# Six multiplies of the identity by itself between the second and the third scores product

### Which function is being tuned?

```python
x = _layernorm(x + attn(x))     # 32 query heads of 8, 8 key and value heads
x = _layernorm(x + xattn(x, ctx_2048))
x = _layernorm(x + ffn(x))

def attn(x):
    Q, K, V = x @ Wq.T + bq, x @ Wk.T + bk, x @ Wv.T + bv
    Q, K = rope(Q, K)
    w = softmax(Q @ K.T / sqrt(8))
    return (w @ V) @ Wo.T + bo
```

### What was edited?

Six products of the 128 x 128 identity by itself, in f32, go into the first 128 columns of `bank_y`, ahead of the third scores product. Nothing reads them.

```diff
     def tensor(pe):
+        def keep_busy(times):
+            pe.wait_ge(qkv_used, 1)
+            for _ in range(times):
+                pe.matmul(bank_y[:, 0:P], ident[:], ident[:], start=True, stop=True)
+
...
         for r in range(3):
             turn_stack(0, r)
         for n in range(3):
+            if n == 2:
+                keep_busy(6)
             scores(0, n)
         pe.wait_ge(zeroed, 6)
         for b in range(NB):
```

### What did one profiled run look like?

How to read it: one execution, slowest core, us unless ns; L and a number is a source line. 1 busy time by engine, 2 the same in 40 slices (tenths; PEclk the granted TensorE clock), 3 DMA queues, 4 the chain that set the end, 5 groups by cost and what they waited for, 6 DMA issues and landing times.

```text
span 296.4 us, 4915 instructions; the slowest of 8 cores (294.3 to 296.4 us)
## 1 busy us (share of the span) xinstructions
PE 242.1 (82%) x1552; PEld 206.6 (70%) x1552; DVE 205.4 (69%) x600; ACT 181.3 (61%) x505; POOL 156.3 (53%) x178
## 2 busy tenths in 40 slices
PE   3779988573898879897998756499898999999991
PEld 1357545262777758786786643398898999999991
DVE  1657885889666798898989888665544655555554
ACT  1278785245778968878797844066654666656620
POOL 3290001448437674867556313138865888788722
PEclk9958999759589999999999995559999999999998
DMA  4438300209880507353100401217645376561001
GB/s 101 126 142 222 63 2 0 71 25 255 231 277 1 212 2 243 131 195 53 21 0 0 73 1 53 59 49 197 181 156 158 97 187 192 165 174 48 0 2 37
DMA packets 11148, 31.13 MB, mean 105 GB/s; under 512 B 2545, under 2 KB 4338, under 8 KB 10482
## 3 DMA queue, kind: packets, MB, share of 16 engines
q1 hardware_dynamic: 9280, 19.53, 22.6%
q0 software_dynamic: 1296, 11.01, 13.2%
q10 hardware_dynamic: 546, 0.27, 0.4%
HBM read 32.65 MB, written 0.26 MB: 111 GB/s over the span
## 4 chain that ended last, share of the span: by engine, by line
PE 50%; DVE 26%; ACT 10%; POOL 8%; issue 4%; DMA 1%; POOLq 0%; ACTq 0%; DVEq 0%
PE bank L1487 7%; PE bank L1488 7%; PE bank L1489 7%; POOL sb_b_probs L839 3%; ACT sb_probs L264 3%; PE bank L1504 3%; PE bank L1113 3%; PE bank L1506 3%; PE bank L1505 3%; PE bank L1128 3%; DVE sb_b_st L950 3%; ACT sb_b_probs L910 2%; DVE sb_b_magic L631 2%; PE bank L1138 2%; PE bank L1121 2%
## 5 line engine op out<-in xcount | busy, mean ns | idle before, releaser
L1281 POOL TENSOR_TENSOR sb_e_wl<-sb_e_raw,sb_e_wh 128x768 fp32r<-128x768 f32 x37 | 68.7, 1864 | 24.8 <-ACT sb_e_wh L1297 24.8
L1487 PE MATMUL bank<-sb_x_h,sb_e_wh 128*128 128x256 f32 x160 | 46.1, 288 | 0.0
L1488 PE MATMUL bank<-sb_x_h,sb_e_wl 128*128 128x256 f32 x160 | 45.8, 287 | 0.0
L1489 PE MATMUL bank<-sb_x_l,sb_e_wh 128*128 128x256 f32 x160 | 45.7, 286 | 0.0
L1335 ACT ACTIVATE sb_e_hid_h<-bank 128x256 fp32r<-128x256 f32 x40 | 15.4, 385 | 33.4 <-DVE bank L1429 31.1
L1297 ACT ACTIVATE sb_e_wh<-sb_e_raw 128x768 fp32r<-128x768 f32 x40 | 33.7, 844 | 0.0
L1487 PEld LDWEIGHTS bank<-sb_x_h,sb_e_wh 128*128 128x128 f32 x160 | 31.3, 196 | 0.0
L1488 PEld LDWEIGHTS bank<-sb_x_h,sb_e_wl 128*128 128x128 f32 x160 | 31.3, 195 | 0.0
L1489 PEld LDWEIGHTS bank<-sb_x_l,sb_e_wh 128*128 128x128 f32 x160 | 31.3, 195 | 0.0
L839 POOL TENSOR_TENSOR sb_b_probs<-sb_b_probs,sb_b_precip 128x512 f32<-128x512 f32 x16 | 19.7, 1229 | 20.8 <-DVE sb_b_precip L973 20.8
L1431 DVE TENSOR_TENSOR sb_e_hid_l<-bank,sb_e_hid_h 128x256 fp32r<-128x256 f32 x40 | 17.0, 425 | 19.5 <-ACT sb_e_hid_h L1335 19.5
(11 more groups left out here) (193 smaller groups left out, 671.3 us busy)
## 6 DMA issues: line engine op xcount, KB each, us to landing
sb_e_raw<-w_tiles SPq DMA_DIRECT2D x40, 384.0 KB, 3.9
sb_w<-w_pairs POOLq DMA_DIRECT2D x4, 1536.0 KB, 8.4
sb_sel<-sel POOLq DMA_DIRECT2D x1, 2560.0 KB, 11.9
sb_wc_raw<-wc_pairs SPq DMA_DIRECT2D x4, 512.0 KB, 5.4
sb_wp<-wproj_pairs POOLq DMA_DIRECT2D x4, 512.0 KB, 8.6
sb_xT<-xT SPq DMA_DIRECT2D x1, 256.0 KB, 3.7
sb_w_o<-w_oT SPq DMA_DIRECT2D x1, 256.0 KB, 3.5
sb_xres<-x SPq DMA_DIRECT2D x1, 256.0 KB, 4.7
```

The costliest lines, as they stand in the source:

```text
L1281: pool.tensor_tensor(w_l[k][:], e.raw[t % RAWS][:], w_h[k][:].bitcast(F32), ALU.subtract).then_inc(w_ready, 1)
L1487: pe.matmul(bank[:, 0:NT], w_h[k][:, col], e.x_h[:, c, :], start=(c == 0), stop=False)
L1488: pe.matmul(bank[:, 0:NT], w_l[k][:, col], e.x_h[:, c, :], start=False, stop=False)
L1489: mm = pe.matmul(bank[:, 0:NT], w_h[k][:, col], e.x_l[:, c, :], start=False, stop=(c == KC - 1))
```

### How long did it take before?

| what | value |
| --- | --- |
| median of 3 runs | 298.61 us |
| the profiled execution, own time | 298.17 us |
| its span on the slowest core (core 4) | 296.4 us |
| spans of the eight cores | 294.3 to 296.4 us |
| mean granted TensorE clock of the cores | 0.911 to 0.927 |
| PE busy | 242.1 us (82%) |
| DVE busy | 205.4 us (69%) |
| ACT busy | 181.3 us (61%) |
| chain that ended last, by engine | PE 50%, DVE 26%, ACT 10%, POOL 8% |
| chain within 12 to 27 us, by line | ACT L264 21.4%, DVE L407 15.9%, PE L516 15.7%, PE L524 11.6% |

### What happened to the run time?

Run time stayed within half a per cent, down by 0.3%.

With the six multiplies the kernel takes 297.23 us (median of 15 runs) against 298.43 us before (15 runs). The ratio is 0.997 with a 95% interval of 0.9957 to 0.9982: faster by 0.3%, some 0.9 us, where 299.2 us was forecast.

The account below looks back on a forecast made before the run. The prediction took a ring of waits between TensorE, VectorE and ScalarE to bound the attention's head. Plus 1 to 1.5 us overrun, minus 0.5 us back, gave near plus 0.7 us: 299.2 us, range 297.0 to 301.2.

Parts of the forecast that it names:

- the gap behind the second scores product: TensorE idle 1.53 us between second and third scores products, ended by ScalarE's first exponentials; the six multiplies go there.
- the steps: Head of the attention: TensorE's score products and transposes on the chain; two steps could give back at most 1.6 us.
- price: Cost of the six multiplies on TensorE, as twelve instructions: 3.4 us or, at full clock, 1.7 us.
- the multiplies start at half clock: In TensorE's gap: granted clock falls inside 14 to 16 us, back only inside 24 to 26 us.
- the sum: Whole change: plus 1 to 1.5 us for the multiplies, minus 0.5 us given back, near plus 0.7 us.
- The forecast overrun: Multiplies outlast the 1.53 us gap by 1.9 us at low clock, about 1 us if it rises; summed as 1 to 1.5.
- The early products: Four TensorE instructions early in the run, given as 320 columns, 2.87 us, full granted clock; used to scale the price.
- what comes back: Head of the attention: TensorE without a hole, clock perhaps rising sooner; at most 1.6 us, counted as 0.5 us.
- What the forecast described: At the head: multiplies start at half clock and overrun the gap; an earlier clock rise gives back 0.5 us.
- The faster case that the forecast named: Clock rises during the multiplies, they overrun by little, both steps run at full clock: about 297.2 us.
- the clock is full behind 26 us either way: Rest of the kernel after 26 us: full clock with or without the change, so it only moves along.

### Why was the prediction wrong?

Main cause: the six multiplies keep TensorE's clock from falling from its upper level, 2.4 GHz, to 1.2 GHz at the head of the attention, and fit into a gap in which the engine stood idle, so on a core at full clock they cost nothing. The time from the first scores product to ScalarE's sixth group of exponentials fell from 10.59 to 9.78 us (mean of eight cores); behind it the two profiled executions take the same time, 269.97 and 269.93 us. With the same multiplies cut to 4 columns each, the clock fell on every core and the kernel took 298.40 us beside 298.10 us before.

- Right: that the gap behind the second scores product lies on the way of the steps, and that six f32 products are twelve instructions whose price is to be held against it. With twelve products in place of six the third scores product came 0.71 us later and the gain was gone (298.27 us).
- Wrong, and the step that decided: that the multiplies start at half clock. This was read from the slowest core, where the clock fell near 14.9 us, ahead of the gap. On six of the eight cores it fell only between 15.9 and 19.4 us, with the gap under way or over. After the change six cores came to the multiplies at full clock and kept it, and there these take 1.50 us, and not the 3.4 us (or, with a rise on the way, some 2.5 us) that the sum took. The forecast overrun of 1 to 1.5 us did not come.
- Mis-sized: the gap. It was taken as the idle time of the slowest core, 1.53 us; with the clock up TensorE is done with the second product earlier, and the multiplies have 1.50 us of work and 0.39 us of idle behind it, 1.89 us in all. The price was high too: 1.7 us at full clock for what took 1.50 us, and 3.4 us at half clock for what took 2.76 us on a core where the clock was down. The early products by which the half-clock price was scaled have 384 columns in the records, and not the 320 that the forecast said; with 384 it would have been 2.9 us. Nor did these run at full clock, as the forecast has it: four of them took 2.87 us, and in the run with 4 columns four of the same form took 1.54 us on one core.
- Mis-sized: what comes back. 0.5 us was counted. ScalarE had two idle waits for transposes at half clock, 0.70 and 0.28 us; both are gone at full clock, and cores with the clock up throughout need 9.61 to 9.64 us instead of 10.01 to 11.00 us. The two waits are 0.98 us of the 1.39 us between the slowest cores; some 0.3 us more lie ahead of the first exponentials, which start 1.26 us behind the first scores product and not 1.54 us. The 0.5 us was not worked out from these waits, which stand in the timeline of ScalarE before as idle time.
- What the forecast described does happen, on a core whose clock is down when the multiplies begin. After the change this was so on one core: they took 2.76 us, and the third product started 3.30 us after the first and not 2.47 or 2.73 us as on the two cores of that kind before, an overrun of 0.6 to 0.8 us where 1 to 1.9 us was forecast. The clock was back near 18.3 us, and the stretch took 10.58 us beside 10.73 and 11.00 us on those two: on that one core what came back paid for the overrun. With 4 columns, where the clock did not come back so soon, such cores needed 11.6 to 11.7 us.
- The faster case that the forecast named, that the clock rises during the multiplies and both steps run at full clock, was put at 297.2 us; 297.23 us were measured. On most cores the clock did not have to rise: it never fell. So the number agrees by luck as much as by the mechanism.
- Read wrong, without weight for the outcome: that the clock is full behind 26 us either way. On the slowest core it was low again in stretches between about 52 and 89 us and between 177 and 200 us, before as after.

By the Trainium skill, page "TensorE: Matmul & The Clock Gate", section "HAM oscillation — how this bites in real kernels", a kernel that waits some 3 to 5 us for its transfers between bursts of matmuls has its clock throttled again in each wait, and the next burst starts cold. This case's trace agrees in kind, behind a shorter wait: with the six multiplies moved ahead of the key transposes, a core that idled 1.73 us was at half clock behind the gap, and a scores product took 0.79 us instead of 0.50 us.

### What carries over to other kernels?

Where an engine's speed depends on what it did shortly before, read the granted clock on every core before pricing added work: the slowest core need not be the typical one. Filler work is free only up to the length of the gap it fills: here six multiplies cost nothing on the cores at full clock, twelve gave the whole gain back, and the same six with 4 columns each kept nothing. And what a faster stage is worth can be read in large part from what the pacing engine waits for it, here two waits of 0.70 and 0.28 us, which stand in that engine's own timeline.

### What did the runs show of the hardware?

- Twelve f32 instructions took 1.50 us at 128 columns and 1.40 us at 4 columns, both at full granted clock, and at half clock 2.76 us at 128 and 2.56 us at 4 columns. So for so short a product the columns hardly set the duration. The clock behind them did differ: with 4 columns it fell on all five cores that came in at full clock, with 128 columns on none of six.
- The granted clock in the record reads 1.00 from the start of the span up to the first change that is recorded, which is not what the durations say: in the kernel with 4 columns, four f32 instructions of 384 columns took 2.77 us on core 0 and 1.54 us on core 2, both from 8.6 to 8.7 us on and both under a clock of 1.00. The Trainium skill says on its page "TensorE: Matmul & The Clock Gate", section "What's actually happening", that the default state is throttled and activity releases the throttle. Early durations of 2.77 us, beside 1.54 us on another core, agree with that; the recorded 1.00 does not.
